# A new order for the instruction lists of every engine and of the transfer queue, and a bias added by a product over 128 rows

## The diff under test

All lists are put in a new order, entry by entry: those of TensorE, ScalarE, VectorE and GpSimd as far as they are written out, and the queue's, whose entries were loops before and are functions now. The loops over steps 32 to 63 keep their order. In the queue phi (2 MB) and the last group of x move behind the first transpose of the attention weights; `place_context` and `place_values` are the copies of the context's and its values' rows to other partitions.

```diff
+        bqv_rows = r_diff[:, 0:D]
         bqv_row = r_diff[0:1, 0:D]
...
-            for g in range(G):
+            def load_x(g):
                 b, t0 = divmod(g * GT, MT)
-                for i in range(GT if g == 0 else 1):
-                    part_of = slice(t0 + i, t0 + i + 1) if g == 0 else slice(t0, t0 + GT)
-                    sp.dma_start(xres_b[:, b, part_of], x_tiles[:, b, part_of]).then_inc(x_first[i] if g == 0 else x_in[g], 16)
-                if g == 0:
-                    sp.dma_start(hq, ctx_rows.rearrange("b j d -> j b d")).then_inc(hq_in, 16)
-                if g == 1:
-                    sp.dma_start(wqv, w_qv.rearrange("(k p) e -> p k e", p=P)).then_inc(wqv_in, 16)
-            sp.dma_start(phi32, phi_rows).then_inc(phi_in, 16)
...
-            for halves, low, lo_ready, count, placed in ((hqh, hq_low, hq_lo, 1, hq_placed), (hwh, hw_low, hw_lo, 2, hw_placed)):
-                if halves is hwh:
-                    turn_attn(0)
-                    turn_attn(1)
...
-            for g in range(2, 6):
-                turn_attn(g)
-            for g in range(6, G):
-                turn_attn(g)
...
-            load_experts(0)
-            load_experts(1)
-            for t in range(OWN):
-                turn_own(t)
-            for c in range(2, NC):
-                load_experts(c)
+            load_first(0); load_first(1); load_first(2); load_first(3); load_context(); load_x(1); load_wqv()
+            load_x(2); load_x(3); load_x(4); load_x(5); load_x(6); place_context(); turn_attn(0); load_phi()
+            place_values(); turn_attn(1); load_x(7); turn_attn(2); turn_attn(3); turn_attn(4); turn_attn(5)
+            turn_attn(6); turn_attn(7); turn_xn2(0); turn_xn2(1); turn_x1(3, 0); turn_x1(2, 0); turn_x1(2, 1)
+            turn_x1(3, 1); turn_x1(4, 0); turn_x1(4, 1); turn_x1(5, 0); turn_x1(6, 0); turn_x1(6, 1); turn_x1(5, 1)
+            turn_x1(7, 0); turn_x1(7, 1); load_experts(1); load_experts(0); turn_own_low(0); turn_own_high(0)
+            turn_own_low(1); turn_own_high(1); turn_own_high(2); load_experts(2); turn_own_low(2); turn_own_low(3)
+            load_experts(3); turn_own_high(3); load_experts(4); load_experts(5); load_experts(6); load_experts(7)
+            store(0); store(1); store(2); store(3)
             sp.wait_ge(result_out, 16 * OWN)
...
             pool.tensor_copy(ident_half, ident[:, :]).then_inc(ident_set, 1)
+            pool.memset(bqv_rows, 0.0).then_inc(bqv_zero, 1)
             pool.memset(part, 1.0 / S).then_inc(part_set, 1)
...
+            act.wait_ge(bqv_zero, 1)
             act.dma_start(bqv_row, b_qv.rearrange("(a d) -> a d", a=1)).then_inc(small_in, 16)
...
                     wait(dve, y_hi, c)
+                    wait(dve, y_lo, c)
                     dve.tensor_tensor(y32, misc_ps[:, :].rearrange("p (k e) -> p k e", k=KT), bias[:, c % 2],
...
-                    pe.matmul(hw_ps[b], ones[0:1, 0:J], bqv_row, start=False, stop=True).then_inc(hw_done, 1)
+                    pe.matmul(hw_ps[b], ones[:, 0:J], bqv_rows, start=False, stop=True).then_inc(hw_done, 1)
...
```

VectorE's list, at the start and around step 0 of the second part:

```diff
-            stats_x(0); wsim_copy(); stats_x(1); sim_weights(); x_low(0, 1); x_low(0, 0); context_row(); stats_x(2)
-            sim_most(0); stats_x(3); stats_x(4); attn_divide(0); x_low(1, 0); x_low(1, 1); attn_low(0); stats_x(5)
-            x_low(2, 0); sim_most(1); x_low(2, 1); context_low(); batch_top_local(0); stats_x(6); row_cut(0)
-            attn_divide(1); x_low(3, 0); attn_low(1); values_low(); x_low(3, 1); sim_most(2); stats_x(7); row_copy(0)
...
-            add_x1(6, 1); add_x1(6, 0); own_copy(0, 1); stats_x1(6); x1_low(4); x1_low(5); add_x1(7, 0); add_x1(7, 1)
-            stats_x1(7); own_copy(0, 2); own_copy(0, 3); x1_low(6); own_copy(1, 0); xn2_low(1); own_copy(1, 1)
-            own_copy(1, 2); own_copy(1, 3); x1_low(7); most(0); cuts(0); own_low(0); most(1); cuts(1); most(2)
-            cuts(2); most(3); cuts(3); log_sums(2); own_copy(2, 0); most(4); log_sums(3); cuts(4); own_copy(2, 1)
-            most(5); log_sums(4); cuts(5); own_copy(2, 2); most(6); own_low(1); cuts(6); own_copy(2, 3); log_sums(5)
-            own_copy(3, 0); most(7); cuts(7); most(8); log_sums(6); cuts(8); log_sums(7); most(9); most(10); cuts(9)
...
+            stats_x(0); wsim_copy(); context_low(); stats_x(1); context_row(); x_low(0, 1); sim_weights(); x_low(0, 0)
+            stats_x(2); sim_most(0); x_low(1, 1); x_low(1, 0); attn_divide(0); stats_x(3); attn_low(0); stats_x(4)
+            stats_x(5); sim_most(1); stats_x(6); batch_top_local(0); attn_divide(1); x_low(2, 1); x_low(2, 0)
+            attn_low(1); row_cut(0); values_low(); sim_most(2); w3_low(); x_low(3, 1); x_low(3, 0); row_copy(0)
...
+            add_x1(5, 1); add_x1(5, 0); x1_low(2); stats_x1(5); add_x1(6, 1); x1_low(3); gate(7, 1); gate(7, 0)
+            add_x1(6, 0); stats_x1(6); own_copy(0, 0); own_copy(0, 1); x1_low(4); own_copy(0, 2); own_copy(0, 3)
+            own_copy(1, 0); own_copy(1, 1); x1_low(5); x1_low(6); add_x1(7, 0); add_x1(7, 1); stats_x1(7)
+            own_copy(1, 2); own_copy(1, 3); most(0); cuts(0); most(1); cuts(1); xn2_low(1); x1_low(7); most(2); most(3)
+            cuts(2); cuts(3); own_low(0); own_copy(2, 0); log_sums(2); log_sums(3); most(4); cuts(4); most(5); cuts(5)
+            own_copy(2, 1); own_copy(2, 2); most(6); log_sums(4); cuts(6); log_sums(5); most(7); cuts(7); own_low(1)
```

TensorE's list, at the start, around step 0, and in the tail behind the loop:

```diff
-            warm(0); warm(1); turn_wsim(); warm(2); turn_context(); warm(3); warm(4); warm(5); turn_x(0, 1)
-            turn_x(0, 0); context_row(); warm(6); warm(7); turn_x(1, 0); similarity(0); turn_x(1, 1); values()
-            turn_x(2, 0); turn_x(2, 1); similarity(1); warm(8); warm(9); warm(10); turn_x(3, 0); spread_top(0)
-            turn_x(3, 1); warm(11); batch_row(0); similarity(2); turn_x(4, 0); warm(12); turn_x(4, 1); warm(13)
-            warm(14); warm(15); turn_row(0); hat(0, 1); hat(0, 0); similarity(3); hat(1, 0); hat(1, 1); spread_top(1)
...
-            mix(4, 0); batch_row(3); hat(6, 1); turn_row(3); mix(4, 1); hat(6, 0); mix(5, 0); mix(5, 1); hat(7, 1)
-            own_logits(0, 0); hat(7, 0); mix(6, 1); mix(6, 0); own_logits(0, 1); mix(7, 0); mix(7, 1)
-            own_logits(0, 2); own_logits(0, 3); own_logits(1, 0); own_logits(1, 1); own_logits(1, 2); own_logits(1, 3)
-            differences_of(0); differences_of(1); own_logits(2, 0); differences_of(2); differences_of(3)
-            differences_of(4); own_logits(2, 1); differences_of(5); own_logits(2, 2); differences_of(6); slots_of(5)
-            own_logits(2, 3); own_logits(3, 0); differences_of(7); differences_of(8); slots_of(6); differences_of(9)
-            differences_of(10); slots_of(7); own_logits(3, 1); differences_of(11); own_logits(3, 2); own_logits(3, 3)
...
+            warm(0); warm(1); warm(2); turn_wsim(); warm(3); warm(4); warm(5); warm(6); warm(7); turn_context()
+            warm(8); warm(9); warm(10); context_row(); turn_x(0, 1); turn_x(0, 0); warm(11); warm(12); warm(13)
+            turn_x(1, 1); similarity(0); turn_x(1, 0); values(); turn_x(2, 0); similarity(1); warm(14); turn_x(2, 1)
+            warm(15); hat(0, 1); hat(0, 0); spread_top(0); turn_x(3, 1); similarity(2); turn_x(3, 0); batch_row(0)
+            turn_row(0); turn_x(4, 0); turn_x(4, 1); hat(1, 0); similarity(3); turn_x(5, 1); hat(1, 1); spread_top(1)
...
+            batch_row(3); mix(4, 1); turn_row(3); mix(5, 0); mix(5, 1); hat(7, 1); hat(7, 0); mix(6, 1); mix(6, 0)
+            own_logits(0, 0); own_logits(0, 1); own_logits(0, 2); own_logits(0, 3); own_logits(1, 0); own_logits(1, 1)
+            mix(7, 0); mix(7, 1); own_logits(1, 2); own_logits(1, 3); differences_of(0); differences_of(1)
+            differences_of(2); differences_of(3); own_logits(2, 0); own_logits(2, 1); differences_of(4)
+            differences_of(5); own_logits(2, 2); differences_of(6); differences_of(7); own_logits(2, 3)
+            differences_of(8); differences_of(9); slots_of(5); slots_of(6); slots_of(7); differences_of(10)
+            differences_of(11); own_logits(3, 0); differences_of(12); differences_of(13); slots_of(8); slots_of(9)
+            differences_of(14); slots_of(10); slots_of(11); slots_of(12); differences_of(15); own_logits(3, 1)
...
-            mix_outs(64); slots_of(64); mix_outs(65); mix_outs(66); mix_outs(68); mix_outs(72); mix_outs(73)
-            mix_outs(74); slots_of(65); slots_of(66); slots_of(67); slots_of(68); mix_outs(76); experts_of(69)
+            mix_outs(64); mix_outs(65); mix_outs(66); mix_outs(68); mix_outs(72); slots_of(64); slots_of(65)
+            mix_outs(73); slots_of(66); slots_of(67); slots_of(68); mix_outs(74); mix_outs(76); experts_of(69)
```

More of the change, by code:

```diff
@@ L411, in _, with place_context, place_values @@
-            for k in range(2):
-                sp.wait_ge(mix_done[k], G)
-            def turn_own(t):
+            def place_context():
+                sp.wait_ge(hq_lo, 1)
```

(64 more changed lines are left out.)

144 lines of the change are left out of this document (82 added, 62 removed).

## The program it belongs to

```python
def xattn(enc, ctx):            # enc = layernorm(x): 4 x 1024 x 256, ctx: 4 x 77 x 256
    Sim = (enc @ w1)[:, :, None] + (ctx @ w2)[:, None, :] + einsum('bid,bjd->bij', enc * w3, ctx) + b_sim
    hat = einsum('bij,bjd->bid', softmax(Sim, axis=2), ctx)
    bar = einsum('bi,bid->bd', softmax(max(Sim, axis=2), axis=1), enc)[:, None, :]
    return concatenate([enc, hat, enc * hat, enc * bar], -1) @ W_qv + b_qv

def ffn(x, phi, W, b):          # x: 4 x 1024 x 256, phi: 256 x 64 x 32
    logits = einsum('bmd,dnp->bmnp', x, phi)
    slots = einsum('bmd,bmnp->bnpd', x, softmax(logits, axis=0))      # over the batches
    y = einsum('bnpd,nde->bnpe', slots, W) + b[None, :, None, :]
    combine = softmax(logits.reshape(b, m, n * p), -1)                # over all 2048 slots
    return einsum('bnpd,bmnp->bmd', y, combine)

x = x + xattn(layernorm(x), ctx)
x = x + ffn(layernorm(x), phi, W, b)
```

## The kernel as it stood

| what | us |
|---|---|
| median of 3 runs | 367.33 (366.94 to 367.99) |
| span of the profiled execution, slowest core | 379.6 |
| TensorE busy | 353.0 (93%) |
| VectorE busy | 290.5 (77%) |
| GpSimd busy | 274.6 (72%) |
| ScalarE busy | 269.4 (71%) |

### One profiled run, no edit

The page is one execution under the profiler, slowest core; times in us unless marked ns, Lnnn a source line. Parts: engine busy times, 40 slices in busy tenths (PEclk is TensorE's granted clock), DMA queues, the critical chain, the costliest instruction groups (busy, mean ns, idle before and its releaser), DMA issues.

```text
span 379.6 us, 8646 instructions; the slowest of 8 cores (374.4 to 379.6 us)
## 1 busy us (share of the span) xinstructions
PE 353.0 (93%) x3109; PEld 277.1 (73%) x3109; DVE 290.5 (77%) x522; ACT 269.4 (71%) x603; POOL 274.6 (72%) x299
## 2 busy tenths in 40 slices
PE   4888799989898899998899998999999999999996
PEld 3757588877667377675777787788788788788785
DVE  2799968897995888888799987888668668657713
ACT  2668886865356579786889777888768768768740
POOL 3255499869697748787899868897777777777750
PEclk9989999999998998899998889989889889889899
DMA  7995311211245369965704362070070080080001
GB/s 176 239 301 162 85 30 28 58 31 28 56 85 103 64 135 277 245 123 111 112 3 150 101 206 45 16 235 3 16 236 2 6 245 2 8 244 2 2 0 57
DMA packets 65845, 38.21 MB, mean 101 GB/s; under 512 B 40860, under 2 KB 65239, under 8 KB 65547
## 3 DMA queue, kind: packets, MB, share of 16 engines
q1 hardware_dynamic: 65785, 37.65, 39.9%
q10 hardware_dynamic: 18, 0.00, 0.0%
HBM read 26.53 MB, written 0.52 MB: 71 GB/s over the span
## 4 chain that ended last, share of the span: by engine, by line
PE 62%; DVE 14%; issue 7%; POOL 5%; ACT 5%; DMA 4%; SPq 1%; DVEq 0%; ACTq 0%; POOLq 0%
PE log_ps L1206 28%; PE slot_ps L1223 10%; PE out_ps L1254 6%; DMA r_x<-in_x 4%; PE misc_ps L1240 4%; DVE small L800 2%; PE slot_ps L1166 2%; PE slot_ps L1170 2%; PE out_ps L1186 2%; DVE r_at L968 2%; PE misc_ps L1166 1%; PE misc_ps L1170 1%; POOL r_diff L481 1%; PE out_ps L1103 1%; SPq L375 1%
## 5 line engine op out<-in xcount | busy, mean ns | idle before, releaser
L1206 PE MATMUL log_ps<-r_phi,r_x 128*128 128x256 f16 x1152 | 147.6, 289 | 6.1 <-DVE r_at L968 6.0
L1206 PEld LDWEIGHTS log_ps<-r_phi,r_x 128*128 128x128 f16 x1152 | 118.2, 103 | 29.7 <-issue 10.1
L519 POOL TENSOR_TENSOR r_gate<-r_at 128x512 f32<-128x512 f32 x64 | 84.3, 1321 | 25.1 <-ACT r_at L701 24.8
L952 DVE TENSOR_REDUCE r_attn<-log_ps 128x256 f32<-128x768 f32 x64 | 61.0, 954 | 30.7 <-PE log_ps L1206 29.8
L968 DVE SCALAR_TENSOR_TENSOR r_at<-r_attn,log_ps 128x768 f32<-128x768 f32 x64 | 60.6, 950 | 2.3 <-POOL r_gate L519 1.1
L533 POOL TENSOR_TENSOR r_diff<-r_cut,r_diff 128x256 f16<-128x256 f32 x64 | 46.1, 724 | 19.5 <-ACT r_diff L723 19.2
L701 ACT ACTIVATE r_at<-r_at 128x768 f32<-128x768 f32 x64 | 53.3, 832 | 5.6 <-DVE r_at L968 4.4
L1223 PE MATMUL slot_ps<-r_diff,r_own 128*128 128x256 f16 x384 | 53.8, 289 | 0.0
L527 POOL TENSOR_TENSOR r_ctx<-r_gate 128x256 f32<-128x256 f32 x64 | 48.4, 760 | 6.7 <-DVE r_ctx L960 6.2
L960 DVE SCALAR_TENSOR_TENSOR r_ctx<-r_at,r_ctx 128x256 f32<-128x256 f32 x64 | 44.6, 697 | 10.6 <-ACT r_ctx L715 10.2
L1223 PEld LDWEIGHTS slot_ps<-r_diff,r_own 128*128 128x128 f16 x384 | 39.3, 103 | 8.2 <-issue 1.3
(11 more groups left out here) (147 smaller groups left out, 611.1 us busy)
## 6 DMA issues: line engine op xcount, KB each, us to landing
r_w<-in_L_ffn_W SPq DMA_DIRECT2D x8, 2048.0 KB, 10.2
r_x<-in_x SPq DMA_DIRECT2D x7, 512.0 KB, 13.6
r_own<-in_L_ffn_phi SPq DMA_DIRECT2D x1, 2048.0 KB, 15.1
r_diff<-in_L_ffn_b SPq DMA_DIRECT2D x32, 64.0 KB, 6.9
r_w<-in_L_xattn_W_qv SPq DMA_DIRECT2D x1, 1024.0 KB, 9.8
r_x<-in_x SPq DMA_DIRECT2D x4, 128.0 KB, 3.3
out<-r_x SPq DMA_DIRECT2D x4, 128.0 KB, 1.8
r_w<-in_ctx SPq DMA_DIRECT2D x1, 308.0 KB
```

The lines of the kernel that those rows point to most:

```text
L519: pool.tensor_tensor(pair_sum[:, s % 2], e[:, 0:2], e[:, 2:4], ALU.add).then_inc(pair_ready, 1)
L952: dve.tensor_reduce(top[:, s % 2], diffs_ps[s % 2].rearrange("p b n -> p n b"), AX.X, ALU.max).then_inc(diff_top, 1)
L1206: last = pe.matmul(diffs_ps[s % 2][:, b - 1], dxt[:, g, xs, t, h], phh[:, ws, h, c * CW:c * CW + CW], start=(n == 0 and h == 0), stop=(n = ...
```

## Expected

TensorE was taken as the bound in the untouched 120 us loop, with VectorE nearly as full before it. About 3 us from each earlier stretch, less 2 us for the clock, net 4 us: 363.5 us, range 358.5 to 369.0 us.

## Measured

Change in run time: -3.3%.

| | before | after |
|---|---|---|
| median, us | 367.33 (366.94 to 367.99) | 355.09 (354.34 to 355.63) |
| ratio, with 95% interval | | 0.9674 (0.9645 to 0.9703) |
| span of the profiled execution, slowest core, us | 379.6 | 353.2 |
| mean granted clock, the two dies | 0.933, 0.946 | 0.990, 0.989 |

The account below looks back on a forecast made before the run.

Parts of the forecast that it names:

- The 3 us from the attention part: Before 120 us: earlier first transposes and 14 warm-up groups, not eight, before the first similarity save about 3 us.
- The 3 us from the second stretch, 120 to 240 us: From 120 to 240 us, with TensorE idle for 7.2 us: the new lists save about 3 us.
- Two reductions ahead of the last cut: After the mix's last product: VectorE does two first reductions and cuts before the last group's lower half; second stretch's 3 us.
- The 2 us given back by the clock: Granted clock is 0.97 in the stretch with most idle time, 0.88 with none, so 2 us come off the gain.
- its 120 us window: Loop from 240 to 360 us: TensorE has no idle time, the list is untouched, so its 120 us stay.
- The wide product: Matmul streams the same 256 columns, with one short added memset on GpSimd while it waits for statistics: costs nothing.
- The tail: After the loop: the new list only sets the same products in another order on the engine already the chain.
- The stall that was named as the way to a slower kernel: Second stretch: differences run ahead to step 9, full rings hold ScalarE; about 371 us; chance of slower 0.25.

Follow-up runs that it names:

- its second profile: The kernel before, nothing changed, profiled once more because its first profile showed a lower granted clock: 365.32 us, a span of 363.3 us, clocks of 0.999 and 0.997.

## Review

### Why the prediction missed the range, and where the gain came from

The direction was right (faster, at 0.62), the place half right, the sizes wrong: 363.5 us with a range down to 358.5 us, and 355.09 us measured.

**The main cause.** The gain is the new order of the second part: the last mix group, the core's own logits and steps 0 to 31. With that alone new and the attention's lists old, the kernel took 357.6 us against 366.5 us before, 8.9 us of the gain. In comparable executions TensorE is idle for 12.9 us between 120 and 244 us before and for 4.7 us after, and busy equally long over the whole run (329.4 and 328.7 us). The work is the same; the in-order lists wait less for each other. Before, GpSimd stood for 10.4 us at subtractions whose input ScalarE had not made yet, in 7.2 of them with a sum behind in its list that was ready, and TensorE for 9.6 us at buffers that VectorE had not freed; after, it is 1.1 and 1.8 us. That these waits are what the order removed is read from the traces; no run removed one of them alone.

**The 3 us from the attention part: not in the stretch where they were expected.** The prediction expected them from earlier transposes and warm-up groups moved ahead. The first `hat` product did move, from 40.2 to 30.1 us on the slowest cores, but TensorE was idle for 10.8 us between 20 and 120 us in both kernels, and with the attention's new order in front of the old second part step 0 started at 137.6 us, not at 133.6 us: the last group's gated values came later, and TensorE waited 5.7 us for them in one piece. An early event was counted as a gain although VectorE was busy for 87 of the 100 us in both kernels; that VectorE paced the stretch is a reading and not shown. The attention's new order is not worthless, though: behind it the new second part took 355.1 us and behind the old attention 357.6 us (ratios to before of 0.9674, 0.9645 to 0.9703, and 0.9743, 0.9707 to 0.9779). Of these 2.5 us 1.2 are in the median core, the rest is a slowest core that lags less.

**The 3 us from the second stretch, 120 to 240 us: the term that was mis-sized.** It measured 9.3 us: 3.0 us at the start of step 0 and 6.3 us in steps 0 to 31. The bound was the idle time of a profile with a low clock. There TensorE's products take longer (289 ns each on average against 272 ns in the execution at 0.995 to 1.0), and part of its waits is hidden behind them: 7.2 us of idle time between 120 and 240 us, where the same kernel at full clock shows 12.9 us in the same window. The sign stood in the page of the profile: a mean clock of 0.93, and a span 12 us above the median time. It was read past.

**Two reductions ahead of the last cut.** This was named as the second stretch's lever, with VectorE as what holds the chain from 123.03 us to the first reduction. In that chain ScalarE and GpSimd hold 5 of the 12 us: the cut of the last group waits for its input from them. The same pieces at full clock, start and duration in us:

```profile
128.80 1.58 ACT r_diff L570 x3
130.45 2.38 POOL r_diff L481
132.85 1.06 ACT r_xn L640
133.94 1.22 DVE r_xn L868
```

In the kernel after the chain reaches the first reduction through TensorE's own logits and differences instead. By itself the lever does not do it: with the new entries around the start of step 0 alone, six own logits ahead of the last mix group and the two reductions ahead of the cut, step 0 started 1.1 us earlier, and the next eight steps took 4 us longer; the kernel took 370.3 us against 367.4 us.

**The 2 us given back by the clock: not there.** It was read from two stretches of the execution with the low clock. In the comparable ones the clock is 1.00 in the loop both before and after, and the loop takes 95.4 and 94.9 us. The loop was rightly left out of the gain; that its 120 us window was what a run takes was wrong.

**What held.** The wide product is nearly free (365.7 us alone, 0.9976 with an interval of 0.9954 to 0.9998). The tail gave nothing: from the last reduction to the end of the span it is 23.7 us before and 24.1 us after. The stall that was named as the way to a slower kernel, the differences running ahead before the first slots product, did not come: steps 8 to 12, where that product stands, took 10.8 us instead of 16.8, and 4.8 us of that lead are given back in steps 12 to 20.

**What stays open.** Which entries carry the 6.3 us of steps 0 to 31 is not settled. The second part's list of one engine alone, or of two, was not tried, and the expert loads of the queue changed their order together with the compute lists. With the core's own work alone moved to its new places the old order took 374.1 us, and with it moved back the new order took 372.5 us. In the latter steps 20 to 32 took 38.9 us, 3.0 us less than in the kernel before, so most of the 4.2 us won there belong to the order of the steps' own entries. A cut at step 20 was run only where one die stood at a granted clock of about 0.86 in every execution; on the other die, at 0.94 to 0.96, the kernel that was new up to step 20 had a median span 6.7 us shorter than before and the reverse one 1.0 us, which is not enough to split the gain. Why the attention's new order is worth 2.5 us in front of the new second part and costs 4 us in front of the old one was not traced.

### What to carry to other kernels

When lists of several in-order engines are reordered together, count the idle time of every engine in the stretch, at full clock, and take as the gain what of it the new lists can fill; an event that comes earlier is no gain while another engine paces the stretch. Compare the profile's span and clock with the median time before any row is used: here 379.6 us beside 367.3 us meant that the trace was of an unusual execution. And treat the order as one thing: the whole second part in the new order won 2.6% by itself, but small pieces of it put into the old order made this kernel 0.7 and 1.9% slower.

### What the runs showed of the hardware

A wait of TensorE can cost more than its length. Behind a wait of 5.71 us a group of 18 products took 3.96 us, behind one of 3.36 us 3.56 us, where the same group takes 2.13 us otherwise. The granted clock there, as a mean of windows, is between the levels of 1.2 and 2.4 GHz (the kernel after with the own work at its old places; span, busy time of PE, PEld, DVE, ACT, POOL, granted clock, DMA share, GB/s):

```profile
140.00:145.00 5.00, 1.11 (x6) 0.82 (x7) 3.80 (x5) 4.71 (x8) 5.00 (x4) 0.59 0.65 115
145.00:150.00 5.00, 5.00 (x30) 3.33 (x29) 3.98 (x7) 3.68 (x10) 4.92 (x6) 0.73 0.98 297
150.00:155.00 5.00, 5.00 (x43) 3.90 (x41) 2.95 (x5) 3.91 (x8) 2.85 (x4) 1.00 0.93 244
```

In and behind the wait it is 0.59 and 0.73, and 1.00 in the window that follows. A wait of almost the same length did not have that price in the kernel with only the entries around the start of step 0 new:

```profile
144.69 2.12 PE L1226 MATMUL log_ps<-r_phi,r_x 128*128 128x256 f16 x18 [3.16 <-DVE r_at L988]
```

The granted clock is 1.00 before, in and behind that wait of 3.16 us, so the length of a wait alone does not tell what it costs. In the kernel after, TensorE has no wait above 1.7 us between 95 and 133 us on the core that was looked at, and none above 1.5 us between 120 and 245 us.

The kernel before has executions in which the clock stays near 0.82 in whole windows of the dense loop, with 289 ns instead of 272 ns for a product on average over the kernel, and steps 32 to 63 then take 108.0 us instead of 95.4. The same window of its first and its second profile, slowest core:

```profile
320.00:340.00 20.00, 20.00 (x171) 15.66 (x169) 13.00 (x18) 14.96 (x35) 14.65 (x17) 0.82 0.41 118
320.00:340.00 20.00, 20.00 (x186) 17.91 (x183) 16.92 (x21) 16.82 (x41) 17.07 (x19) 1.00 0.40 115
```

The Trainium skill, page "TensorE: Matmul & The Clock Gate", Part 1, says that a peak-current limiter takes a whole die to 13/16 of its clock, a third state beside the two; the window at 0.82 agrees with that figure. That it is the whole die is not what is measured here. With the attention's order alone new, cores 1 and 3, of one die and in one execution, show in the same window (core 1 first):

```profile
150.00:180.00 30.00, 29.49 (x190) 20.27 (x189) 25.84 (x40) 22.49 (x46) 22.84 (x21) 0.81 0.70 143
150.00:180.00 30.00, 25.98 (x201) 19.14 (x199) 26.81 (x41) 23.86 (x47) 25.16 (x25) 1.00 0.80 168
```

Cores 0, 1, 6 and 7 have 0.81 there, cores 2 to 5 have 1.00: pairs of cores, not dies. The same page of the Trainium skill advises counting on the 13/16 clock for sustained dense work on all cores; here most executions do not bear that out, with 1.00 in the loop on the slowest core of both kernels while TensorE is busy for 96 of 96 us before and 95.5 of 96 us after.

The Trainium skill, page "PSUM — Partial Sum Buffer", section "Engine vs sequencer instructions", calls the queues of ScalarE, VectorE and GpSimd strict FIFO. The trace agrees: GpSimd's 11 waits of 10.4 us in all stand at the entry whose input is missing, and nothing behind it starts, though in 7.2 us of them something behind it was ready.
